# Audio tower with a state-space mixer: GpSimd splits the expert weights at another place in its body

### What is the reference?

```python
h = tokens(x, W, b, gamma, beta)      # patches of 16 samples, stride 8 -> 31 tokens; einsum; layer norm
a = layernorm(h)
xn = layernorm(a) * ln_w + ln_b       # the mixer
z, xBC, dt_raw = split(xn @ W_in)
xBC = silu(causal_conv4(xBC) + conv_b)
dt = softplus(dt_raw + dt_bias); decay = exp(dt * A)
y = scan(decay, dt, xh, B, C) + D * xh
g = y * silu(z)
h = h + (rms_norm(g) * rms_w) @ W_out + a
w = one expert of three per sequence, by softmax(mean(layernorm(h)) @ Wg.T)
h = h + w * (gelu(layernorm(h) @ W1[e] + b1[e]) @ W2[e] + b2[e])
```

### Which lines change?

`split_experts` is called earlier in GpSimd's body: right behind the mixing factors of group g-2 and the skip factors of the second half of group g-1, and ahead of the row statistics of group g-3 and the norms of group g. The sixth piece is split in body 7 (NG - 1) where it was split in body 8 (NG).

```diff
                         ALU.mult).then_inc(p_mix, 1)
                 if live(g - 1):
                     skip_factors(g - 1, 1)
+                if not isinstance(g, int) or 2 <= g < NG - 1:
+                    split_experts(g - 2)
+                elif g == NG - 1:
+                    split_experts(PIECES - 1)
                 if live(g - 3):
                     u = g - 3
                     st = Steps(pool, p_o, PO, u)
@@ -887,10 +891,6 @@
                     root_b(g, 0)
                     skip_factors(g, 0)
 
-                if not isinstance(g, int) or 2 <= g < NG - 1:
-                    split_experts(g - 2)
-                elif g == NG:
-                    split_experts(PIECES - 1)
                 if live(g - 1):
                     q = g - 1
                     st = Steps(pool, p_dt, 2, q)
```

### What does the profiler show before the change?

The page is one execution under the profiler, slowest core; times in us unless marked ns, Lnnn a source line. Parts: engine busy times, 40 slices in busy tenths (PEclk is TensorE's granted clock), DMA queues, the critical chain, the costliest instruction groups (busy, mean ns, idle before and its releaser), DMA issues.

```text
span 415.6 us, 8178 instructions
## 1 busy us (share of the span) xinstructions
PE 334.2 (80%) x2236; PEld 313.9 (76%) x2237; DVE 260.9 (63%) x776; ACT 173.1 (42%) x373; POOL 192.6 (46%) x353
## 2 busy tenths in 40 slices
PE   3829879969979969969979979963308999899991
PEld 3829769959969959959969959953208988888981
DVE  0634678877977977977976877162514655566542
ACT  1611575644653653654553736210004444344430
POOL 2005354554654653663663481131055466666543
PEclk9968998978979979979969955556557999999998
DMA  8633050050050050040020000000011111111100
GB/s 227 150 103 101 3 164 3 6 160 1 25 159 5 24 158 4 21 158 4 20 58 7 20 4 24 0 9 11 18 46 29 30 38 35 34 31 30 26 16 22
DMA packets 16617, 20.62 MB, mean 50 GB/s; under 512 B 7047, under 2 KB 12821, under 8 KB 16397
## 3 DMA queue, kind: packets, MB, share of 16 engines
q1 hardware_dynamic: 12556, 17.15, 13.9%
q0 software_dynamic: 4032, 3.12, 3.2%
HBM read 16.83 MB, written 3.25 MB: 48 GB/s over the span
## 4 chain that ended last, share of the span: by engine, by line
PE 39%; DVE 17%; issue 14%; POOL 12%; DMA 9%; SPq 5%; ACT 2%; POOLq 1%; DVEq 1%; ACTq 0%
PE bank L1403 8%; DMA hid<-hrow 5%; DVE acc L1245 5%; PE bank L613 4%; PE bank L1401 3%; PE bank L1455 3%; PE bank L643 3%; PE bank L1473 3%; PE bank L1494 2%; POOL rows L426 2%; SPq L716 2%; DMA rows<-hid,idg 2%; PE bank L1480 2%; PE bank L1430 2%; POOL rs L833 2%
## 5 line engine op out<-in xcount | busy, mean ns | idle before, releaser
L1403 PE MATMUL bank<-WT,xTh 128*124 128x384 f32 x256 | 87.4, 396 | 0.1
L1401 PE MATMUL bank<-WT,xTl 128*124 128x192 f32 x240 | 65.4, 273 | 0.0
L1245 DVE SCALAR_TENSOR_TENSOR acc<-taps,cw,acc 128x240 f32<-128x240 f32 (+2 forms) x96 | 52.4, 545 | 5.9 <-ACT acc L980 5.9
L1403 PEld LDWEIGHTS bank<-WT,xTh 128*124 128x124 f32 x256 | 53.6, 209 | 0.3 <-issue 0.3
L1401 PEld LDWEIGHTS bank<-WT,xTl 128*124 128x124 f32 x240 | 50.8, 212 | 0.0
L643 PE MATMUL bank<-W2s,hTh 128*124 x108 | 34.2, 365 | 6.9 <-DVE hTl L577 6.7
L1455 PE MATMUL bank<-xnh,WIh 96*128 96x248 f32 x112 | 33.3, 298 | 0.0
L1455 PE MATMUL bank<-xnl,WIh 96*128 96x248 f32 x112 | 33.0, 295 | 0.0
L1455 PE MATMUL bank<-xnh,WIl 96*128 96x248 f32 x112 | 33.0, 295 | 0.0
L426 POOL DMA_INDIRECT rows<-hid,idg x18 | 25.8, 1432 | 12.3 <-issue 12.3
L437 POOL DMA_INDIRECT out<-res,ids x18 | 24.6, 1366 | 13.6 <-issue 13.6
(11 more groups left out here) (194 smaller groups left out, 888.2 us busy)
## 6 DMA issues: line engine op xcount, KB each, us to landing
xraw<-in_x SPq DMA_DIRECT2D x16, 512.0 KB, 5.3
w1raw<-in_L_ffn_W SPq DMA_DIRECT2D x6, 288.0 KB
w2raw<-in_L_ffn_W SPq DMA_DIRECT2D x6, 288.0 KB, 3.5
wtraw<-in_L_tok_W SPq DMA_DIRECT2D x2, 768.0 KB, 7.0
hid<-hrow SPq DMA_DIRECT2D x16, 94.0 KB
wiraw<-in_L_attn_W_in SPq DMA_DIRECT2D x1, 676.5 KB, 11.4
CT<-BC SPq DMA_DIRECT2D x8, 62.0 KB, 4.0
woraw<-in_L_attn_W_out SPq DMA_DIRECT2D x1, 288.0 KB
```

The lines of the kernel that those rows point to most:

```text
L1245: st.did(ve.scalar_tensor_tensor(a[:, :, back * SB:T], p[:, :, 0:T - back * SB], cw[:, i, TAPS - 1 - back:TAPS - back], a[:, :, back * SB: ...
L1401: te.matmul(bE[0:T, DM:2 * DM], lo[:, t % ST, w], WT[:, t, 0:DM], start=False, stop=False, skip_group_check=True)
L1403: last = te.matmul(bE[0:T, 0:2 * DM], hi[:, t % ST, w], WT[:, t, :], start=(t == 0), stop=(t == PL - 1), skip_group_check=True)
```

### How long did it take before?

| | |
|---|---|
| median of 3 runs | 416.71 us (416.68 to 418.02) |
| profiled execution, span | 415.6 us (no separate time is recorded for it) |
| busy PE, VectorE, ScalarE, GpSimd | 334.2, 260.9, 173.1, 192.6 us |
| mean granted TensorE clock | 0.849 of 2.4 GHz |
| granted clock at 144.0 to 149.3 us / 151.0 to 153.9 / 157.3 to 180.0 | 1.00 / 0.50 / 1.00 |
| chain that ended last, by engine | PE 39%, DVE 17%, issue 14%, POOL 12%, DMA 9% |

### What was predicted before the run?

Stage one was taken to be bound by waits through PE, ScalarE and VectorE to the decay matrix, 30.7 us a body. 416.7 - 14.0 - 2.5 + about 1 = 401.2; predicted 401.5 us, between 396 and 408.

### Did it help?

The kernel now needs 4.4% less time.

The changed kernel takes 397.84 us (median of 4 runs, 396.03 to 401.53); the kernel before took 416.69 us beside it. The ratio is 0.956, with a 95% interval of 0.952 to 0.960: 18.85 us less. Forecast were 401.5 us, between 396 and 408. Medians here take every execution of a kernel, ratios and intervals only those within 1.5% of its fastest one.

What follows compares the result with a forecast made beforehand.

Steps and rivals of the forecast that it cites:

- VectorE waits for SBUF access while GpSimd holds it: Stage one, five bodies that split: two VectorE instructions last until GpSimd's weight subtractions end; 1.6 + 1.2 us a body, 14.0 us.
- The half clock may shrink: PE's about 6 us at half clock in a body shorten with less idle time ahead; some 0.5 us a body, 2.5 us.
- Collisions left at the new place: Splitting from 158.0 to 161.5 us, VectorE largely idle or reading PSUM: little of the 2.8 us returns, about 1 us in all.
- The sixth splitting costs nothing where it goes: The sixth piece's splitting moves from one slack place to another, in body 7 instead of body 8: no change in time.
- The way to a slower kernel that was named: Splitting stalls VectorE as much between 158 and 161.5 us and delays row statistics a microsecond a body: about 421 us; chance 0.03.

### Why the forecast held, and which term was mis-sized

The measured cause: while GpSimd subtracts, an instruction of VectorE that reads two SBUF operands waits until the subtraction ends (so does one small copy, which reads one). At the old place this cost VectorE, which set the pace there, 1.6 + 1.2 = 2.8 us a body; PE then stood idle for 3.1 us at the seam of the bodies, where one ends and the next begins, and after that ran 6 to 7 us at half clock. Moving the subtractions took away these stalls and most of the half clock, and a body went from 30.7 to 26.6 us; the five bodies that split won 18.55 us together. Four cases from the traces separate the two, in us from body to body:

| | half clock at the body's start | full clock |
|---|---|---|
| subtractions at the old place | 30.7 (the kernel before) | 28.1 (the kernel before, with idle matmuls, products of constants that nobody reads, in PE's wait) |
| at the new place | 28.0 (one body of the changed kernel with 32 short stores at the old place) | 26.6 (the changed kernel) |

- *VectorE waits for SBUF access while GpSimd holds it, 14.0 us in all.* Right, and shown: at half clock the move is worth 2.7 us a body, 13.5 in five (read from a single body at the new place), and with W2's subtraction alone moved only the stall under W1's remained (an instruction of 2.05 us), and the kernel took 408.9 us, 5.9 less. With GpSimd held at the old place for 2.4 us by short stores, nothing was lost (397.3 us). The Trainium skill, "SBUF — State Buffer", section "Who interferes with whom", says that a VectorE instruction with two SBUF inputs contends with a GpSimd instruction that reads SBUF, and not with one that only writes it. The traces agree: 2.05 us under a subtraction, 0.46 under stores. The small copy reads one SBUF operand and waited all the same (1.06 us); no run here tells why.
- *The half clock may shrink; 0.5 us a body, 2.5 in all.* This is the term that was mis-sized. The forecast held that the mixing factors and the splitting's new place would limit it. With the stalls in place and the clock held up by idle matmuls, the kernel took 401.4 us, 14.75 less than before; in the profiled executions 2.6 us in each of four bodies, and 12.0 in the five. (Another 2.8 us of that difference lies behind body 7, where the two kernels are the same, so the 14.75 is rather high as the price of the clock in stage one.) Behind the stalls' removal the clock is worth less, 28.0 - 26.6 = 1.4 us in a body that loses a long half clock. One of the five had only a short half clock before, and three keep a short one; of the 18.55 us that the five bodies won, 18.55 - 13.5 = about 5 are left for the clock, an estimate, not 2.5.
- *Collisions left at the new place: about 1 us in all.* Too small as well. VectorE was taken to be idle or reading PSUM there. That was so in the trace of before, where it waited 2.21 us for PE at half clock. At full clock that idle time is gone: a one-element guard and a two-column copy (124x2) stall for 0.78 + 0.92 = 1.7 us in a body at full clock, for 0.75 to 1.1 us in one with a short half clock, and for nothing in the one with a long half clock. That is most of why the move is worth 2.7 us a body at half clock and 1.5 at full clock (2.8 - 1.7 = 1.1 by the stalls alone). The 1.4 above is net of it. So this term went wrong because the clock's did.
- *The sixth splitting costs nothing where it goes.* In body 7 it does cost: 24.3 us without it at full clock (the kernel before, with idle matmuls), 25.6 with it. It was paid for by the clock there: before, that body took 26.85 us with a long half clock. Leaving body 8 gained nothing (23.7 us before and after).
- *Sum.* 14.0 + 2.5 - 1 = 15.5 was forecast to come off, 18.85 did. The two mis-sized terms pull in opposite directions, and the clock's is the larger. That they partly cancel is luck, and helped the sum to come within 4 us.

The way to a slower kernel that was named, stalls of the same size at the new place and late row statistics, happened in part: 1.7 of 2.8 us at full clock, where VectorE had no idle time left to take them up. It made the gain smaller, but the stalls and the half clock that went were worth more.

Open: why single times of the changed kernel spread over 5 us. Idle matmuls that keep the clock up at the seam hardly changed it (396.9 to 400.6 us). At least part of it lies behind body 7: there two executions of the same work took 174.7 and 178.9 us, at a mean granted clock of 0.81 and 0.76; why the clock differs was not found. Whether another guard and copy at the new place would win the 1.7 us was not tried; PE is busy for 25.5 of the 26.6 us of a body at full clock, so at most about 1.1 us a body could come off while PE's work stays as it is.

### What carries over to other kernels?

Where one instruction of VectorE is several times longer than its twins, look at what GpSimd runs in the same microseconds: if both end together, move GpSimd's reading instruction to a stretch where VectorE waits or reads PSUM, and look again there, since a faster kernel shifts what it meets. Value PE's idle time not by its length alone: look at the granted clock behind it, and price the half-clock stretch as part of the same cause. A few idle matmuls in the wait show in one run what the clock is worth, as long as they stay out of stretches where PE sets the pace.

### What did the runs show of the hardware?

- Small instructions wait too: in the changed kernel a 1x1 product of VectorE took 0.90 to 1.27 us instead of 0.14, and a copy of two columns 1.06 instead of 0.14, until GpSimd's subtraction had ended. VectorE's statistics (0.32 us) and its additions from PSUM (0.34 us) ran beside it at their usual length.
- In the kernel before, PE's clock fell after 2.0 to 2.2 us of idle time, 0.7 us of small matmuls and 0.9 to 1.0 us more idle, in four bodies, and after single gaps of 3.0 and 3.3 us in two; with 28 matmuls of 128 columns in these gaps it stayed at 1.00 from body to body, up to 7. In the changed kernel it fell behind waits of 1.78, 1.01 and 0.60 us at the seam and not behind 0.53, 0.89 and 0.86, so the length of this wait alone doesn't tell.
- GpSimd's stores overlap: 70 of about 0.1 us each took 2.40 us in all.
